# Attention logits from fp32r stacks of q and k laid twice over the partitions, with the row maxima subtracted by a product of their own

## The diff under test

The parts of q and k are two fp32r numbers (a first part and the rest) instead of three bf16 ones. The stacks have 50 rows (first times first, first times rest, rest times first, and two class rows) and stand twice over the partitions, from row 0 and from row 64; the second stack of k holds the second half of the keys only. The register queries of all 16 heads make one unit of 80 rows, built by 16 products against columns that are zero outside their head. The maxima no longer go into the stack by DMA: after the product of the key logits, a bf16 product of 8 rows adds the negated maxima in PSUM. The product of the values moves behind the class rows, and key logits, subtraction and exps are put between the units of the later heads. The warming products behind the classes are gone, the fin and second exp tiles share memory with earlier ones, and the class rows go out by four DMAs on two queues instead of two on one.

```diff
-    PARTS = 3
-    RUNS = tuple(range(PARTS, 0, -1))
-    ROW_CLASS = FD * sum(RUNS)
-    ROW_MAX = ROW_CLASS + 2
-    ROWS = ROW_MAX + 2
+    SLOTS = (0, FD, 2 * FD + 2)
+    ROW_CLASS = 2 * FD
+    ROWS = 3 * FD + 2
+    HALF = P // 2
     GH = 4
     NG = FH // GH
-    WIN = 32
-    UNITS = GH + 1
+    NR = FH * REG
+    NQP = NQ + 1
+    UNITS = FH + 1
...
-        S1_BANKS = (0, 1, BP)
+        S1_BANKS = (1, 2, 3, 0, 6, 4, 5, 1, 0, 6, 1, 0, 1, 0, 1, 0, 1)
...
-        q_st = sb("q_st", [ROWS, FH, NQ], BF16)
-        k_st = sb("k_st", [ROWS, FH, S], BF16)
+        q_st = sb("q_st", [HALF + ROWS, FH, NQP], F32R)
+        k_st = sb("k_st", [HALF + ROWS, FH, S], F32R)
+        qx = emb_t[0][0:ROWS, :, :].rearrange("p b s -> p (b s)")
...
             def send_part(i, part):
                 st = (q_st, k_st)[i]
-                row = 0
-                for n in RUNS:
-                    slot = part if i == 0 else n - 1 - part
-                    if part < n:
-                        rows = st[row + slot * FD:row + (slot + 1) * FD, :, 0:S]
+                for slot in (((0, 2), (1,)), ((0, 1), (2,)))[i][part]:
+                    for half in range(2):
+                        row = half * HALF + SLOTS[slot]
+                        cols = slice(half * P if i else 0, S)
                         for k in range(KC):
-                            sp.dma_start(rows[:, k * HH:(k + 1) * HH, :],
-                                         qk_parts[:, KC * i + k, part, :]).then_inc(stack_in, 16)
-                    row += n * FD
-            for part, ready in enumerate((part0_ready, part1_ready, part2_ready)):
+                            sp.dma_start(st[row:row + FD, k * HH:(k + 1) * HH, cols].bitcast(F32),
+                                         qk_parts[part][:, KC * i + k, cols].bitcast(F32)).then_inc(stack_in, 16)
+            for part, ready in enumerate((first_ready, rest_ready)):
                 for i in range(2):
                     sp.wait_ge(ready, i + 1)
                     send_part(i, part)
             sp.wait_ge(class_put, 2)
-            for st in (q_st, k_st):
-                src = st[ROW_CLASS:ROW_MAX, 0:1, 0:S].to_broadcast([2, FH - 1, S])
-                sp.dma_start(st[ROW_CLASS:ROW_MAX, 1:FH, 0:S], src).then_inc(class_in, 16)
-            for g in range(NG):
-                sp.wait_ge(mrow_ready, g + 1)
-                sp.dma_start(q_st[ROW_MAX:ROWS, g * GH:(g + 1) * GH, :],
-                             mrow[:, g, :]).then_inc(mrow_in[g], 16)
...
+            nc.gpsimd.tensor_scalar(qx[:, 0:FH * NR], zeros[0:ROWS, 0:1].to_broadcast([ROWS, FH * NR]), 0.0, None,
+                                    ALU.add).then_inc(qx_ready, 1)
             pool.wait_ge(stack_in, 16 * NLOAD)
-            nc.gpsimd.tensor_copy(q_st[0:ROW_CLASS, :, S:NQ], q_st[0:ROW_CLASS, :, 0:REG]).then_inc(qx_ready, 1)
+            pool.wait_ge(qx_ready, 1)
+            own = qx[:, 0:FH * (NR + REG)].rearrange("p (h x) -> p h x", h=FH)[:, :, 0:REG]
+            nc.gpsimd.tensor_copy(own, q_st[0:ROWS, :, 0:REG].bitcast(F32)).then_inc(qx_ready, 1)
+            for i, base in enumerate((0, HALF)):
+                pool.wait_ge(*((qx_ready, 2) if i == 0 else (regs_ready, 2)))
+                nc.gpsimd.tensor_copy(q_st[base:base + ROWS, :, S:NQP],
+                                      q_st[base:base + ROWS, :, 0:NQP - S].bitcast(F32)).then_inc(regs_ready, 1)
+            for i, (base, rows, value) in enumerate(((0, 2, -1.0), (0, 1, 0.0), (HALF, 2, -1.0), (HALF, 1, 0.0))):
+                pool.wait_ge(regs_ready, 3 + i)
+                rows = slice(base + ROW_CLASS, base + ROW_CLASS + rows)
+                nc.gpsimd.tensor_scalar(q_st[rows, :, S:NQP],
+                                        ones[rows, 0:FH * (NQP - S)].rearrange("p (h r) -> p h r", h=FH),
+                                        value, None, ALU.mult).then_inc(regs_ready, 1)
...
+            def minus_reg_max():
+                act.wait_ge(mxt_tr, 1)
+                nc.scalar.activation(mrow[:, :, S:NQ],
+                                     ps[0:HALF + 2 * GH, BM, S:S + NG * REG].rearrange("p (g r) -> p g r", g=NG),
+                                     ACT.Copy, scale=-1.0).then_inc(mrow_ready, 1)
...
+            minus_reg_max()
+            ahead = {4: 1, 7: 2, 10: 3}
             minus_max(0)
-            minus_max(1)
-            for h in range(GH):
-                exps(h)
-            minus_max(2)
-            for h in range(GH, 2 * GH):
-                exps(h)
-            minus_max(3)
-            for h in range(2 * GH, FH):
+            for h in range(FH):
+                if h in ahead:
+                    minus_max(ahead[h])
                 exps(h)
...
+            for v in range(UNITS):
                 dve.wait_ge(s1_mm, v + 1)
-                bank = S1_BANKS[v % len(S1_BANKS)]
-                if i < GH:
+                bank = S1_BANKS[v]
+                if v == 0:
+                    nc.vector.tensor_reduce(mx_reg[:, :], ps[0:NR, bank, 0:S], axis=AX.X, op=ALU.max).then_inc(max_ready, 1)
...
+            def register_logits():
+                for h in range(FH):
+                    mm(ps[0:NR, S1_BANKS[0], 0:S], qx[:, h * NR:(h + 1) * NR], k_st[0:ROWS, h, :],
+                       start=(h == 0), stop=False)
+            def head_logits(h, whole):
+                for t in range(T):
+                    ins = mm(ps[:, S1_BANKS[1 + h], t * S:(t + 1) * S], q_st[0:ROWS, h, t * P:(t + 1) * P],
+                             k_st[0:ROWS, h, :], start=(t == 0), stop=(whole and t == T - 1))
+                return ins
+            def add_class(v):
+                rows = slice(ROW_CLASS, ROW_CLASS + 2)
+                if v == 0:
+                    ins = mm(ps[0:NR, S1_BANKS[v], 0:S], reg_class[rows, 0:NR], k_st[rows, 0, :], start=False, stop=True)
+                else:
                     for t in range(T):
+                        ins = mm(ps[:, S1_BANKS[v], t * S:(t + 1) * S], q_st[rows, 0, t * P:(t + 1) * P],
+                                 k_st[rows, 0, :], start=False, stop=(t == T - 1))
                 ins.then_inc(s1_mm, 1)
+            def logits_by_query(h):
+                pe.wait_ge(max_ready, bank_taken(1 + h))
+                head_logits(h, True).then_inc(s1_mm, 1)
+            def values(t):
+                for e, w in (HI_HI, HI_LO, LO_HI):
+                    for k in range(KC):
+                        ins = mm(ps[:, BM, t * C:(t + 1) * C], xn2_t[e][:, k, t * P:(t + 1) * P],
+                                 w_fkv[w][:, k, C:2 * C], start=(e + w + k == 0), stop=(e == 1 and k == KC - 1))
+                return ins
+            def max_to_rows(stack, cols, turned):
+                for base in (0, HALF):
+                    ins = mm(ps[base:base + 2 * GH, BM, cols], stack.rearrange("p c h -> p (c h)"), turned,
+                             start=True, stop=True)
+                return ins
             def send_max(g):
+                pe.wait_ge(*((mxs_ready, g + 2) if g < NG - 1 else (last_max_step, 2)))
+                pe.wait_ge(mrow_ready, g + 1)
+                for t in range(T):
+                    ins = max_to_rows(mxs[:, g, t, :, :], slice(t * P, (t + 1) * P), ident_bf[:, :])
                 ins.then_inc(mxt_tr, 1)
             def logits_by_key(h):
                 if h >= 2:
                     pe.wait_ge(ex_ready, h - 1)
                 for t in range(T):
+                    base = t * HALF
+                    mm(ps[:, BL + T * (h % 2) + t, 0:NQP], k_st[base:base + ROWS, h, t * P:(t + 1) * P],
+                       q_st[base:base + ROWS, h, :], start=True, stop=False)
+            def minus_max(h):
+                pe.wait_ge(mrow_ready, h // GH + 2)
+                for t in range(T):
+                    rows = slice(t * HALF, t * HALF + 2 * GH)
+                    ins = mm(ps[:, BL + T * (h % 2) + t, 0:NQ], sel[rows, h % GH, :], mrow[rows, h // GH, :],
+                             start=False, stop=True)
                 ins.then_inc(s2_mm, 1)
+            def key_logits(h):
+                logits_by_key(h)
+                minus_max(h)
...
             pe.wait_ge(fkv_lo, 2)
-            for t in range(T):
-                for e, w in (HI_HI, HI_LO, LO_HI):
-                    for k in range(KC):
-                        ins = mm(ps[:, BQ, t * C:(t + 1) * C], xn2_t[e][:, k, t * P:(t + 1) * P],
-                                 w_fkv[w][:, k, C:2 * C], start=(e + w + k == 0), stop=(e == 1 and k == KC - 1))
-            ins.then_inc(v2_mm, 1)
             pe.wait_ge(stack_in, 16 * NLOAD)
-            pe.wait_ge(qx_ready, 1)
-            pe.wait_ge(st_const, 5)
-            pe.wait_ge(v2_ready, 1)
-            logits_of_parts(0)
-            logits_of_parts(1)
-            keep_warm(WARM_SUM, BL)
+            pe.wait_ge(qx_ready, 2)
+            pe.wait_ge(regs_ready, 7)
+            pe.wait_ge(st_const, 2)
+            register_logits()
+            for h in range(GH - 1):
```

(139 more changed lines are left out.)

168 lines of the change are left out of this document (65 added, 103 removed).

## The program it belongs to

```python
def _L0_ffn_ref(x, g_info, W_qkv, W_proj, b_proj):
    B, N, C, H, REG = (1, 2309, 256, 16, 5)
    D = C // H
    qkv = (x @ W_qkv).reshape(Bx, Nx, 3, H, D)
    q, k, v = (qkv[:, :, 0], qkv[:, :, 1], qkv[:, :, 2])
    ...
    sim = (qg_n[None, None] * q_n).sum(-1).mean(-1)
    sim = (sim - sim.min()) / (sim.max() - sim.min())   # over all 8 batches
    pos = sim > 0.9
    logits = jnp.einsum('bqhd,bkhd->bhqk', q * scale, k)

    def masked_attn(tok_mask):
        key_mask = jnp.concatenate([jnp.ones((Bx, REG), bool), tok_mask], axis=1)
        l = jnp.where(key_mask[:, None, None, :], logits, -jnp.inf)
        a = jax.nn.softmax(l, axis=-1)
        return jnp.einsum('bhqk,bkhd->bqhd', a, v)
    x_pos = masked_attn(pos)
    x_neg = masked_attn(~pos)
    reg_out = (x_pos[:, :REG] + x_neg[:, :REG]) * 0.5
    tok_out = jnp.where(pos[:, :, None, None], x_pos[:, REG:], x_neg[:, REG:])
    out = jnp.concatenate([reg_out, tok_out], axis=1).reshape(Bx, Nx, Cx)
    return out @ W_proj + b_proj

h = _L0_tok_ref(x, L0_tok_embeddings, L0_tok_project_kernel)
h = h + _L0_attn_ref(_layernorm(h, axis=-1), ...)      # linear attention, 32 heads
h = h + _L0_ffn_ref(_layernorm(h, axis=-1), ...)
```

## The kernel as it stood

| what | value |
|---|---|
| time, median of 3 (range) | 123.8 us (123.71 to 124.67) |
| the profiled execution: its time, its span | 122.69 us, 121.0 us (core 5) |
| busy: PE, PEld, DVE, ACT, POOL | 107.2, 80.7, 86.8, 59.0, 43.6 us |
| 92 to 104 us, busy of 12.0 us: PE, DVE, ACT, POOL | 11.82, 10.40, 3.10, 1.72 us |
| 104 to 112 us, busy of 8.0 us: PE, DVE, ACT, POOL | 8.00, 4.98, 6.70, 0.00 us |
| DMA of the stacks | 12 of 64 KB for q and 12 of 64 KB for k |
| DMA at 66.6 to 75.6 us (three slices) | 102, 108, 100 GB/s; engines 0.3, 0.4, 0.4 busy |

### Its profile

The page is one execution under the profiler, slowest core; times in us unless marked ns, Lnnn a source line. Parts: engine busy times, 40 slices in busy tenths (PEclk is TensorE's granted clock), DMA queues, the critical chain, the costliest instruction groups (busy, mean ns, idle before and its releaser), DMA issues.

```text
span 121.0 us, 2569 instructions; the slowest of 8 cores (118.0 to 121.0 us)
## 1 busy us (share of the span) xinstructions
PE 107.2 (89%) x945; PEld 80.7 (67%) x945; DVE 86.8 (72%) x288; ACT 59.0 (49%) x125; POOL 43.6 (36%) x63
## 2 busy tenths in 40 slices
PE   4978919986989988999899999989979999999971
PEld 1543805874879877898799899979764345534540
DVE  4427880437392999999857979898975899937762
ACT  3132222317442696879629857572472013987310
POOL 2788797005870089346806184400000011100000
PEclk9999995899999999999999999999999999999999
DMA  2893985000101000101601344200000000000002
GB/s 52 190 267 81 146 219 156 27 0 3 42 23 27 0 0 3 46 5 40 131 8 31 102 108 100 58 0 0 0 0 5 10 0 1 7 3 0 0 3 87
DMA packets 7398, 5.98 MB, mean 49 GB/s; under 512 B 1021, under 2 KB 6874, under 8 KB 7386
## 3 DMA queue, kind: packets, MB, share of 16 engines
q1 hardware_dynamic: 6600, 4.65, 15.4%
q0 software_dynamic: 512, 1.05, 4.1%
q10 hardware_dynamic: 274, 0.13, 0.4%
HBM read 3.94 MB, written 0.26 MB: 35 GB/s over the span
## 4 chain that ended last, share of the span: by engine, by line
PE 70%; DVE 18%; ACT 5%; issue 4%; POOLq 0%; POOL 0%; DVEq 0%
PE ps L1160 7%; PE ps L1228 7%; PE ps L1152 6%; PE ps L1124 6%; PE ps L1195 6%; PE ps L1167 5%; DVE mx L1040 4%; PE ps L1445 4%; PE ps L1434 3%; DVE eps_sd L791 3%; PE ps L1203 2%; PE ps L1182 2%; PE ps L1320 2%; PE ps L1468 2%; PE ps L1454 2%
## 5 line engine op out<-in xcount | busy, mean ns | idle before, releaser
L333 POOL DMA_INDIRECT emb<-in_embeddings,ids x16 | 15.5, 970 | 5.0 <-issue 2.5
L378 POOL TENSOR_TENSOR gq_part<-gq_part,gq_bias 128x544 f32<-128x544 f32 x6 | 8.3, 1383 | 17.2 <-ACT gq_part L503 16.9
L1124 PE MATMUL ps<-warm 128*128 128x512 bf16 x29 | 10.8, 440 | 1.5 <-DVE warm L669 1.5
L510 ACT ACTIVATE kv<-ps,rs 128x512 f32<-128x512 f32 x16 | 10.4, 684 | 3.2 <-PE ps L1160 2.9
L1040 DVE TENSOR_REDUCE mx<-ps 128x2 f32<-128x512 f32 x16 | 10.2, 683 | 0.6 <-PE ps L1398 0.5
L647 ACT ACTIVATE ex<-ps 128x522 f32<-128x522 f32 x16 | 9.0, 603 | 1.8 <-PE ps L1434 1.7
L1195 PE MATMUL ps<-vk,q_t 128*128 128x144 f32 x64 | 9.1, 286 | 0.0
L1195 PEld LDWEIGHTS ps<-vk,q_t 128*128 128x128 f32 x64 | 8.4, 190 | 0.1
L1160 PE MATMUL ps<-qkv_emb_hi,emb_t_hi 128*128 128x512 f32 x16 | 7.0, 435 | 0.0
L1152 PE MATMUL ps<-gq_gram_hi,emb_t_hi 128*128 128x400 f32 (+1 forms) x16 | 5.4, 336 | 1.7 <-DVE emb_t_lo L726 1.3
L489 ACT ACTIVATE gq_sq<-gq 128x512 f32<-128x512 f32 x7 | 4.4, 628 | 5.0 <-DVE gq L771 3.1
(11 more groups left out here) (270 smaller groups left out, 308.5 us busy)
## 6 DMA issues: line engine op xcount, KB each, us to landing
aqkv<-in_attn_qkv_t SPq DMA_DIRECT2D x3, 256.0 KB, 5.3
q_st<-qk_parts SPq DMA_DIRECT2D x12, 64.0 KB
k_st<-qk_parts SPq DMA_DIRECT2D x12, 64.0 KB
fkv<-in_ffn_qkv SPq DMA_DIRECT2D x1, 512.0 KB, 7.7
aproj_b<-in_attn_proj_bias SPq DMA_DIRECT2D x1, 257.0 KB
fq<-in_ffn_qkv SPq DMA_DIRECT2D x1, 256.0 KB
emb<-in_embeddings,ids POOLq DMA_INDIRECT x16, 3.8
aproj_t<-in_attn_proj_t SPq DMA_DIRECT2D x1, 256.0 KB, 6.0
```

What stands on the lines that cost most here:

```text
L333: nc.gpsimd.indirect_dma_start(out=emb[:, n, :], out_offset=None, in_=embeddings, in_offset=bass.IndirectOffsetOnAxis(ap=ids[:, n:n + 1].b ...
L378: nc.gpsimd.tensor_tensor(gq_part[:, b % 3, :, :], gq_part[:, b % 3, :, :], gq_bias[:, :].unsqueeze(1).to_broadcast([P, T, GW]), ALU.add). ...
L510: nc.scalar.activation(kv[:, t, :, :, 0:QP].rearrange("p k j c -> p (k j) c"), ps[:, BK + t, :].rearrange("p (k c) -> p k c", c=QP), ACT.R ...
L1124: mm(ps[:, bank, :], warm[:, 0:P], warm[:, :], start=True, stop=True)
```

## Expected

Behind the classes, ScalarE's exps would end at 109.3 us (3.9 us earlier) or TensorE's 18.0 us of products at 111.1 (1.6 us earlier); the middle, 2.5 us, gave 121.3 us, range 119.9 to 123.2 us.

## Timing with the edit

Slower: a run takes 13.4% more time than it did.

| | before | changed |
|---|---|---|
| time, median (range) | 123.75 us (123.42 to 124.67) | 140.55 us (140.32 to 146.44) |
| ratio to before, 95% interval | | 1.134 (1.126 to 1.142): slower |
| spans of the cores | 118.0 to 121.0 us | 136.2 to 139.0 us |
| mean granted TensorE clock of the cores | 0.978 to 1.000 | 0.853 to 0.875 |
| core 0: start of the product that turns the classes | 90.0 us | 90.6 us |

The kernel is 13% slower. Up to the classes 0.6 us moved on core 0; the rest of the loss lies behind them. In some executions, of any of these kernels, cores of one die show a lower granted clock than the others and the time is longer (the 146.44 us above), and the ratios here leave these out.

A forecast was written before the change was run, and what follows sets the result against it.

The forecast's parts named there:

- every product at the length it had before: TensorE behind the classes: product counts times lengths from the profile before, such as 0.12 us or 0.11 us each.
- the DMA hop of the maxima: Behind the classes: the DMA hop of each group's maxima is dropped, along with warming products and three of four register maxima.
- the whole gain of 2.5 us: Whole kernel: the middle between 3.9 us earlier by ScalarE and 1.6 us earlier by TensorE, tail unchanged.
- 18.0 us on TensorE: From 93.1 us: values, class rows, logits, subtraction, weighted values and turning sum to 18.0 us, ending at 111.1 us.
- a pair of key-logit products at 0.24 us: Key logits behind the classes: 3.8 us of TensorE in all, by product counts.
- the pair on the two halves of the partitions overlaps: TensorE behind the classes: if products on the two partition halves overlap, ScalarE's end at 109.3 us holds instead of 111.1.
- at most 0.2 us was forecast: Up to the classes: the register products fit where the values' product was, so class rows come at most 0.2 us later.
- the way to a slower kernel that the prediction named: Stacks of 2.7 MB land late, PE waits about 5 us, time about 126 us; unlikely, slower by over 1% 0.08.
- one of its two cases: Behind the classes: ScalarE sets the pace and ends at 109.3 us, or TensorE does and ends at 111.1 us.
- the prediction's 16 exps and three copies: ScalarE behind the classes: sixteen exps of 0.6 us and three copies of 0.38 us end at 109.3 us.
- The first exp, forecast at 98.6 us: Behind the classes: four heads' maxima at about 97.0 us, then splitting, turning and copying; first exp at about 98.6 us.

## Afterwards

### Why the prediction was wrong

The prediction was 121.3 us, 2.5 us faster; the kernel took 140.55 us, 17 us slower.

**Main cause: TensorE's clock.** The prediction took every product at the length it had before, that is, at 2.4 GHz, and asked only how many there were. That step failed. From the wait for the class rows to the projection the changed kernel ran at a granted clock of 0.50 (1.2 GHz) for over 30 us, with TensorE busy all the time. Two things made it so:

- The products of the stage contract few rows: 50 in the logits, where the kernel before had 96 to 100, and 8 in the new subtraction of the maxima. The kernel before, with its logits cut to 50 rows and nothing else, took 137.5 us instead of 123.9, and on core 0 its clock fell after more than 6 us in which TensorE was never idle. In the profiled execution one core happened to keep its clock, and had a span of 121.5 us against 131.7 to 136.6 on the others; in each of the other three, one or two did. The other way round, with the wait filled by 15 warming products of 128 rows the changed kernel took 138.9 us, and its clock was back at 1.00 and fell again in the stage; with either the logits or the subtraction widened as well (to 114 and 128 rows) it held on all cores, and the times were 131.2 and 131.5 us. Against the kernel before, measured beside each, that is 12% slower without and 8% slower with the wider products.
- In the kernel as changed, the 3.4 us in which TensorE waits for the class rows took the clock away first, and nothing in the stage gave it back. Filling the wait alone took the ratio to the kernel before only from 1.13 to 1.12. Logits of 114 rows with the wait left as it is left the clock at 0.50 and the time at 143.7 us. In the kernel before, a wait of 3.8 us put in at the same place dropped the clock too, but it was back after some 6 us, and the time was 130.4 us (one execution).

The Trainium skill, "TensorE: Matmul & The Clock Gate", section "What's actually happening", says that the gate follows how busy TensorE has been recently. The fall in the wait agrees with that. The 30 us behind it do not, if busy means the busy time of the profile: TensorE is busy for 4.00 us of every 4.00 at 0.50. The measurement decides.

The clock's share is 12 us or more: core 0 takes 46.8 us from the product that turns the classes to its end. With the wait filled and the subtraction widened it keeps the clock and takes 34.8 us, some 1.8 of them for the widening. The kernel before took 28.3.

**A copy that the sum left out.** The prediction counted the DMA hop of the maxima as removed, and did not look at the copies of the class rows, which the same change made 108 KB instead of 30 KB. They run over two partitions at about 20 GB/s, land 6.0 us after the issue on the chain, and leave TensorE idle for 3.4 us, more than the whole gain of 2.5 us that was forecast. The Trainium skill, "DMA: Bandwidth & Descriptors", section "Why a DMA increments its semaphore by 16 and not by 1", has the number of engines follow from the outer sizes of both sides, which for 2 partitions is 2. The trace agrees: the DMA share is 0.11 of 16 engines, or 1.8.

**TensorE's work was set too low.** The sum put 18.0 us on TensorE from the classes to the last exp. It took a pair of key-logit products at 0.24 us, from a run of twelve products of one kind, and had no term for waits of TensorE. In the run that keeps the clock, with the wait filled and the subtraction widened, the same stretch of core 0's chain is 26.3 us. The filled wait is 3.3 of the difference and the widening some 1.8. Of what is left, about 3 us, TensorE's waits for ScalarE are 2.2 us (0.8 for the copy of the values, 1.4 for negated maxima and exps). The logits by query and by key took 3.3 and 4.1 us instead of 2.9 and 3.8, the values and class rows 3.0 instead of 2.4, and the turnings up to there 1.5 instead of 1.9. Where a pair of key logits stands alone between other products, as for more than half of the heads, it takes 0.32 us. So the forecast gain was not there at the full clock either: the runs that keep it are 7 to 8% slower than before.

The prediction left open whether the pair on the two halves of the partitions overlaps. The trace shows no overlap: at the half clock two products of 262 columns would take 0.44 us one after the other, an estimate from 1.2 GHz, and the pair took 0.52.

**What held.** The stage behind the classes decides, and the front hardly moved: the classes are turned at 90.6 us on core 0, against 90.0, where at most 0.2 us was forecast. The stacks of 2.7 MB were in place at 80 us, 8 us before TensorE's first product of them, so the way to a slower kernel that the prediction named was the wrong one. That TensorE and not ScalarE sets the pace of the exps was one of its two cases, and is what happened: even at the full clock, in the run with the wait filled and the subtraction widened, they took 17.1 us from first to last, against the 10.7 that the prediction's 16 exps and three copies need on ScalarE. The first exp, forecast at 98.6 us, began at 104.7 in the changed kernel.

**Open.** Why 114-row logits hold the clock once it is up, and do not bring it back for some 30 us, was not settled. Half of those rows multiply zeros for the first half of the keys, and the widened subtraction multiplies constants; no run separated the number of rows from the values in them. The wider products also take longer, and that was not separated either. Why one or two cores kept their clock when the logits of the kernel before were cut to 50 rows is open too.

### What to carry to other kernels

When a change makes products narrower in rows, look at the granted clock row of the profile before counting products: fewer rows at the same columns save little (in the kernel before, a bf16 product of 256 columns took 0.27 us over 2 rows and over 98), and can cost the clock for a whole stage. Give every row that is copied over a few partitions its own line in the sum, by its bytes and the rate such a copy shows in the trace. A busy engine is no proof of its speed: compare the length of one product, or the clock column, stretch by stretch.

### What was not expected of the hardware

- The clock can fall while TensorE is never idle: with the logits of the kernel before cut to 50 rows it went from 1.00 to 0.50 on core 0 at about 94.5 us, after more than 6 us of unbroken work, with 128-row warming products in the mix.
- Holding and regaining differ: the changed kernel's mix with logits of 114 rows held 1.00 for over 20 us when the wait was filled and, starting at 0.50 when it was not, stayed there for some 30 us. With the logits at 50 rows and fifteen products of 128 rows and 512 columns put behind the wait, the clock was back about 4 us after the first of them (102.5 to 106.7 us, core 1), and was lost again at about 113.5 us.
- Alternating with other products, a pair of fp32r key logits takes up to 0.32 us over 50 rows and 0.44 us over 114 at the full clock, where twelve fp32r products of 256 columns in a row took 0.12 us each. The fp32r weight load of 128 columns takes 183 ns, the bf16 one 98 ns.
